# Four two-head bodies per turn of an attention loop, the first four written out ahead of it

## The chip, the cores and the metric

The kernel runs on one core of one Trainium2 chip. The metric is the device time of one execution in microseconds (us). The kernel before was timed three times and its median counts. Besides, one execution was recorded by the hardware profiler, and all rows below are of that one.

## What is computed

A small transformer layer over 8 batches of 1152 tokens (1024 of an image, 128 of text) of 128 channels, in three stages. The first makes tokens, normalises them and makes queries, keys and values for 8 heads of 16 dimensions. The second is an attention whose score is a product over the 16 dimensions, raised to the fourth power. The third is a projection and a feed-forward net. The attention, cut to its core:

```python
diff  = q[:, :, :, None, :] - k[:, :, None, :, :]
s     = sin(R * diff) / diff              # R where diff is near 0
score = prod(s, axis=-1)                  # over the 16 dimensions of a head
a4    = score ** 4
attn  = a4 / (sum(a4, axis=-1, keepdims=True) + 1e-6)
out   = einsum('bhqk,bhkd->bhqd', attn, v)
```

The kernel doesn't divide pair by pair. It writes the product of two dimensions as a matmul of 108 features, and the remaining smooth factor as the exponential of a polynomial, which is a matmul too. Eight pair products and one exponential are then multiplied up.

## The kernel before

There are 64 heads (8 batches of 8), and the attention stage (`fast_attention`) handles two heads in one **body**. A body has 27 **units** (`STEP`); a unit is a piece of 128 keys by 768 queries. Bodies are numbered 0 to 31.

Five engines work on it side by side. Each has its own instruction stream, and they keep in step by semaphores.

- PE (TensorE) fills three PSUM slots with `exponent_fill` (L744) and `pair_fill` (L753), and sums the weighted values with `weigh` (L770). In some units it also makes a part of the next heads' exponent features (`job_part`, L733).
- ACT (ScalarE) copies three slots of the *next* unit out of PSUM: `exponent_ahead` (L855, an exponential), `first_ahead` (L862) and `last_ahead` (L869). It then raises the unit before to the fourth power (L876, L880), with `split_high` (L848) in every third unit and `exponent_job` (L839) in some.
- DVE (VectorE) multiplies six slots into two running products, one instruction each (L973: six per unit). In every third unit it does `split_rest` (L951), and in some `exponent_job` (L943).
- POOL (GpSimd) does `join` (L1004), `complete` (L1010), and the features of later heads (L993, L998).
- SP (SyncE) issues all DMAs: features, powers, heads and values in, sums and features out.

The order within a body is written out by hand. What wraps it is the same on each engine: body 0 stands by itself, with constants in place of a loop register, and a loop over j from 1 to 31 runs the others:

```python
step(0, True)
with act.Fori(1, BH // 2) as j:
    step(j, False)
```

The loops stand at L705 (SP), L827 (PE), L924 (ACT), L982 (DVE) and L1031 (POOL). At the end of a turn each engine jumps back to its own loop's first instruction by itself. Inside the loop a wait's target is j times a constant plus a constant, so ahead of an instruction that waits stands a register instruction that works the target out, where body 0 has a constant. At the turn from one body to the next the order of units is the usual one: unit 26 of one body already prepares unit 0 of the next, and `head_ready` makes PE wait for the next head's features there, in body 0 too.

Of the kernel before, what the change touches and what calls it, by code (L numbers as in the profile page):

```python
# [39 lines left out]
BH = BATCH * HEADS  # L40
# [449 lines left out]
CHAIN_SLOTS, AHEAD_SLOT = (0, 2), 1  # L490
LANES = 32
UNITS = STEP
SECOND = KT
FREE = 2 * KT
GNORM = 1.0 / (GSCALE ** 2 * 9)
# [49 lines left out]
def fast_attention(nc, A, S):  # L545

    with ExitStack() as ctx:
# [43 lines left out]
        with nc.Block() as block:  # L591
            @block.sync
            def _(sp):
                flag = sp.value_load(S["flag"][0:1, 0:1], min_val=0, max_val=1)
                with sp.If(flag > 0):
# [106 lines left out]

                    load_pows(1, 1)
                    body(0, True)
                    with sp.Fori(1, BH // 2) as j:  # L705
                        body(j, False)
                    last_body = BH // 2 - 1
                    store_feat(last_body + 1, TILES - 1)
                    out_group(last_body, 2)
# [12 lines left out]
            def _(pe):  # L722
                flag = pe.value_load(S["flag"][0:1, 0:1], min_val=0, max_val=1)
                with pe.If(flag > 0):
# [99 lines left out]
                    pe.wait_ge(first_copied, 1)  # L824
                    pair_fill(0, PAIRS - 1, AHEAD_SLOT).then_inc(last_filled, 1)
                    step(0, True)
                    with pe.Fori(1, BH // 2) as j:  # L827
                        step(j, False)
                    for w in (-2, -1):
                        weigh(BH // 2, w)  # L830

            @block.scalar
            def _(act):
                flag = act.value_load(S["flag"][0:1, 0:1], min_val=0, max_val=1)
                with act.If(flag > 0):
# [69 lines left out]
                    def step(j, first):  # L905
                        for w in range(STEP):
                            u = STEP * j + w
                            exponent_ahead(u + 1, w + 1)
                            if (w - 2) % KT == KT - 1 and not (first and w < 2):
                                read_sums(*((j, w - 2) if w > 1 else (j - 1, STEP + w - 2)))  # L910
                            first_ahead(u + 1, w + 1)
                            if w % EVERY == 1:
                                split_high(j + 1, w // EVERY)
                            last_ahead(u + 1)
                            if not (first and w == 0):
                                square(u - 1, w - 1)
                            if w in JOBS:
                                ahead, side, i = JOBS[w]
                                exponent_job(2 * j + ahead, ahead % 2, side, i)
                            if not (first and w == 0):  # L920
                                square_again(u - 1, w - 1)

                    step(0, True)
                    with act.Fori(1, BH // 2) as j:  # L924
                        step(j, False)
                    square(STEP * BH // 2 - 1, -1)
                    square_again(STEP * BH // 2 - 1, -1)
                    read_sums(BH // 2 - 1, STEP - 1)

            @block.vector  # L930
            def _(dve):
                flag = dve.value_load(S["flag"][0:1, 0:1], min_val=0, max_val=1)
                with dve.If(flag > 0):
                    dve.wait_ge(consts_in, 16 * CONSTS)
                    for i, (a, b) in enumerate(((0, 2), (2, 5), (5, 6), (6, 3))):
                        nc.vector.tensor_scalar(r_[:, b:b + 1], r_[:, a:a + 1], r_[:, a:a + 1], None, ALU.mult).then_inc(scaled, 1)
                        dve.wait_ge(scaled, i + 1)
                    dve.memset(r_[:, 1:2], 0.0).then_inc(scaled, 2)

                    def exponent_job(h, par, side, i):  # L940

                        dve.wait_ge(high_made, JPH * h + NQ * side + i + 1)
                        nc.vector.scalar_tensor_tensor(ex[:, par, side, 1, i * QC:(i + 1) * QC], feat_ps[0:LROWS, 0:QC],  # L943
                                                       lift[:, side:side + 1], ex[:, par, side, 0, i * QC:(i + 1) * QC],
                                                       ALU.add, ALU.subtract).then_inc(job_done, 1)

                    def split_rest(g, tile):

                        slot = tile % SLOTS
                        dve.wait_ge(high, TILES * g + tile + 1)  # L950
                        nc.vector.scalar_tensor_tensor(part[:, slot, 1, :], uu[:, slot, :], GSCALE, part[:, slot, 0, :],  # L951
                                                       ALU.mult, ALU.subtract).then_inc(rest, 1)

                    for side in range(2):
                        for i in range(NQ):
                            exponent_job(0, 0, side, i)
                    for tile in range(TILES):
                        split_rest(0, tile)
                    exponent_job(1, 1, 0, 0)

                    def step(j):
                        for w in range(STEP):
                            u = STEP * j + w
                            for c in range(MULS):
                                if c == 0:
                                    dve.wait_ge(first_copied, u + 1)
                                elif c == 1:
                                    dve.wait_ge(joined, u + 1)
                                else:
                                    dve.wait_ge(chained, MULS * u + c - 1)  # L970
                                dve.wait_ge(chain_filled, MULS * u + c + 1)
                                limb = (prod, expo)[c % 2][:, w % RING]
                                nc.vector.scalar_tensor_tensor(limb, slots[:, CHAIN_SLOTS[c % 2], :, 0:QC], GNORM,  # L973
                                                               limb, ALU.mult, ALU.mult).then_inc(chained, 1)
                                if c == 5 and w in JOBS:
                                    ahead, side, i = JOBS[w]
                                    exponent_job(2 * j + ahead, ahead % 2, side, i)
                                if c == 5 and w % EVERY == 1:
                                    split_rest(j + 1, w // EVERY)

                    step(0)
                    with dve.Fori(1, BH // 2) as j:  # L982
                        step(j)

            @block.gpsimd
            def _(pool):
                flag = pool.value_load(S["flag"][0:1, 0:1], min_val=0, max_val=1)
                with pool.If(flag > 0):
                    def multiply(g, tile):

                        slot = tile % SLOTS
                        pool.wait_ge(uv_in[slot], 16 * (slot_sum(LOADS_OF, slot, TILES) * g + slot_sum(LOADS_OF, slot, tile + 1)))
                        nc.gpsimd.tensor_tensor(uu[:, slot, :], uu[:, slot, :], vb[:, slot, :], ALU.mult).then_inc(multiplied, 1)  # L993

                    def even(h, side):

                        pool.wait_ge(pows_in[side], 48 * (h + 1))
                        nc.gpsimd.tensor_tensor(evn[:, side, :], evn[:, side, :], odd[:, side, :], ALU.mult).then_inc(evened, 1)  # L998

                    def join(u, w):  # L1000

                        pool.wait_ge(exped, u + 1)
                        pool.wait_ge(last_copied, u + 1)
                        nc.gpsimd.tensor_tensor(expo[:, w % RING], expo[:, w % RING], last[:], ALU.mult).then_inc(joined, 1)  # L1004

                    def complete(u, w):

                        pool.wait_ge(joined, u + 1)
                        pool.wait_ge(chained, MULS * (u + 1))
                        nc.gpsimd.tensor_tensor(prod[:, w % RING], prod[:, w % RING], expo[:, w % RING], ALU.mult).then_inc(completed, 1)  # L1010

                    for side in range(2):
                        even(0, side)
                    for tile in range(TILES):
                        multiply(0, tile)
                    even(1, 0)
                    join(0, 0)

                    def step(j, first):
                        for w in range(STEP):  # L1020
                            if not (first and w == 0):
                                complete(STEP * j + w - 1, w - 1)
                            if w % EVERY == 0:
                                multiply(j + 1, w // EVERY)
                            join(STEP * j + w + 1, w + 1)
                            if w in EVENS:
                                ahead, side = EVENS[w]
                                even(2 * j + ahead, side)

                    step(0, True)  # L1030
                    with pool.Fori(1, BH // 2) as j:  # L1031
                        step(j, False)
                    complete(STEP * BH // 2 - 1, -1)


# [440 lines left out]
```

## Time and profile before

| | |
|---|---|
| median of 3 runs | 7802.99 us (7781.33 to 7840.06) |
| the profiled execution's own time | 7824.61 us |
| its span, first to last instruction | 7822.8 us |
| first stage, up to the attention's first unit | some 1089 us |
| attention units | 1089 to 7165 us |
| last stage | from there to the end |
| granted TensorE clock over the span | 0.856 of full speed |

A row of a waiting view says which engine and line waited, for what, and for how long. "Issue" there means that the engine waited for nothing that the profile shows: neither a semaphore nor an instruction before it. Rows with an engine name that ends in q are its sequencer: register instructions and branches, which don't count as busy.

### The profile page before, as it was taken

The page shows a single profiled execution, that of the slowest core. Times are in us where ns is not written, and L with a number is a line of the kernel's source. Part 1 is how long each engine was busy: PE and PEld are TensorE (multiplying, and loading weights), DVE is VectorE, ACT ScalarE, POOL GpSimd, SP SyncE. Part 2 cuts the span into 40 slices and gives each one's busy share as a digit, 9 for nine tenths or more (in the row PEclk, how much of TensorE's full clock was granted, in tenths as well). Part 3 has the DMA queues.
Part 4 walks back from the last instruction along what each step waited for, and adds up shares of the span by engine and source line. Part 5 has one row for each costly group of instructions (what it writes and reads, how often), then busy time and mean ns, then how long its engine had stood idle before and what let it go on. Part 6 is the DMA issues. An engine that isn't in the chain of part 4 may idle for free. (4 is left out here: it accounts for less than half of the span.)

```text
span 7822.8 us, 101117 instructions
## 1 busy us (share of the span) xinstructions
PE 5686.3 (73%) x25873; PEld 2393.6 (31%) x25873; DVE 6022.1 (77%) x6424; ACT 4378.3 (56%) x5647; POOL 4659.6 (60%) x2209
## 2 busy tenths in 40 slices
PE   1111048888888888888888888888888888886877
PEld 1110013333333333333333333333333333332555
DVE  4324149888888888888888888888888889897444
ACT  3224036666666666666666666666666666664111
POOL 1112137777777777777777777777777777774000
PEclk6555569999999999999999999999999999997666
DMA  6677654545545555555555454554555555554010
GB/s 149 169 178 191 191 154 150 152 151 152 153 151 156 151 156 156 154 151 155 154 155 152 152 155 153 156 154 151 154 149 152 154 153 155 152 159 137 19 28 21
DMA packets 303840, 1141.21 MB, mean 146 GB/s; under 512 B 36941, under 2 KB 67892, under 8 KB 288756
## 3 DMA queue, kind: packets, MB, share of 16 engines
q1 hardware_dynamic: 303220, 1133.75, 49.5%
q8 instruction: 290, 4.75, 0.2%
q14 instruction: 330, 2.70, 0.1%
HBM read 797.41 MB, written 343.39 MB: 146 GB/s over the span
## 5 line engine op out<-in xcount | busy, mean ns | idle before, releaser
L753 PE MATMUL f_slots<-f_wq,f_wk 108*128 108x384 f16 x13828 | 3163.6, 342 | 724.1 <-DVE f_prod L973 253.3
L973 DVE SCALAR_TENSOR_TENSOR f_prod<-f_slots,f_prod 128x768 f32<-128x768 f32 x2592 | 2461.0, 949 | 502.8 <-PE f_slots L753 399.8
L973 DVE SCALAR_TENSOR_TENSOR f_expo<-f_slots,f_expo 128x768 f32<-128x768 f32 x2592 | 2457.6, 948 | 157.5 <-PE f_slots L753 103.0
L1004 POOL TENSOR_TENSOR f_expo<-f_expo,f_last 128x768 f32<-128x768 f32 x865 | 1598.0, 1847 | 1560.8 <-ACT f_last L869 1560.8
L753 PEld LDWEIGHTS f_slots<-f_wq,f_wk 108*128 108x128 f16 x13828 | 1102.8, 101 | 2971.8 <-DVE f_expo L973 950.4
L1010 POOL TENSOR_TENSOR f_prod<-f_prod,f_expo 128x768 f32<-128x768 f32 x864 | 1814.2, 2100 | 17.1 <-DVE f_expo L973 16.8
L744 PE MATMUL f_slots<-f_ex 98*128 98x384 f16 x5190 | 1064.7, 344 | 157.2 <-issue 97.8
L869 ACT ACTIVATE f_last<-f_slots 128x768 f32<-128x768 f32 x865 | 698.6, 808 | 856.9 <-PE f_slots L753 856.9
L862 ACT ACTIVATE f_prod<-f_slots 128x768 f32<-128x768 f32 x865 | 701.0, 810 | 706.8 <-PE f_slots L753 704.5
L855 ACT ACTIVATE f_expo<-f_slots 128x768 f32<-128x768 f32 x865 | 692.6, 801 | 353.6 <-issue 285.9
L876 ACT ACTIVATE f_pow<-f_prod,f_r 128x768 f32<-128x768 f32 x864 | 803.6, 930 | 113.3 <-POOL f_prod L1010 113.3
L770 PE MATMUL f_av_ps<-f_pow,f_vv 128*17 128x384 f32 x3456 | 761.3, 520 | 113.2 <-ACT f_pow L880 112.5
L993 POOL TENSOR_TENSOR f_uu<-f_uu,f_vb 128x1152 f32<-128x1152 f32 x297 | 783.0, 2636 | 68.9 <-DMA f_vb<-s_ktrig 50.7
L880 ACT ACTIVATE f_pow<-f_pow 128x768 f32<-128x768 f32 x864 | 727.3, 842 | 15.2
L951 DVE SCALAR_TENSOR_TENSOR f_part<-f_uu,f_part 128x1152 f16<-128x1152 f32 x297 | 655.2, 2206 | 71.5 <-ACT f_part L848 71.5
L744 PEld LDWEIGHTS f_slots<-f_ex 98*128 98x128 f16 x5190 | 503.8, 101 | 603.2 <-issue 198.9
L733 PE MATMUL f_feat_ps<-f_odd,f_project 128*98 128x384 f32 x782 | 355.3, 538 | 290.2 <-POOL f_evn L998 284.8
L998 POOL TENSOR_TENSOR f_evn<-f_evn,f_odd 128x1152 f32<-128x1152 f32 x131 | 381.0, 2909 | 208.8 <-DMA f_evn<-s_qpows 184.6
L243 PE MATMUL a_tok_ps<-a_wtok,a_xT 29*128 29x128 f32 x128 | 30.2, 426 | 579.7 <-DMA a_xT<-in_xT 579.7
L437 POOL TENSOR_TENSOR a_pows<-a_pows,a_p 128x1152 f32<-128x1152 f32 x16 | 47.7, 2983 | 647.4 <-ACT a_p L388 621.9
L848 ACT ACTIVATE f_part<-f_uu 128x1152 f16<-128x1152 f32 x297 | 342.9, 1155 | 72.7 <-POOL f_uu L993 72.7
L733 PE MATMUL f_feat_ps<-f_evn,f_project 128*98 128x384 f32 x782 | 341.3, 519 | 0.0
(131 smaller groups left out, 3051.6 us busy)
## 6 DMA issues: line engine op xcount, KB each, us to landing
f_wq<-s_feat SPq DMA_DIRECT2D x195, 648.0 KB
f_wk<-s_feat SPq DMA_DIRECT2D x195, 648.0 KB
s_feat<-f_part SPq DMA_DIRECT2D x396, 288.0 KB, 4.3
f_uu<-s_qtrig SPq DMA_DIRECT2D x301, 216.0 KB
f_vb<-s_qtrig SPq DMA_DIRECT2D x301, 216.0 KB
f_uu<-s_ktrig SPq DMA_DIRECT2D x297, 216.0 KB
f_vb<-s_ktrig SPq DMA_DIRECT2D x297, 216.0 KB
f_odd<-s_qpows SPq DMA_DIRECT2D x66, 576.0 KB
```

What stands on the lines that cost most here:

```text
L733: mm = nc.tensor.matmul(feat_ps[0:LROWS, 0:QC], project[:, side, k, :], pows[:, side, i * QC:(i + 1) * QC], start=(k == 0), stop=(k == 1))
L744: mm = nc.tensor.matmul(slots[:, AHEAD_SLOT, k, 0:QC], ex[:, par, 1, b, kt], ex[:, par, 0, a, q], start=(n == 0), stop=(n == 2))
L753: mm = nc.tensor.matmul(slots[:, slot, k, 0:QC], wk[:, par, pair, kt], wq[:, par, pair, q], start=True, stop=True)
L770: nc.tensor.matmul(av_ps[LANES * k:LANES * k + VW, 0:QC], vv[:, par, tile, :], pow4[:, w % RING, k, :], start=(tile == 0), stop=(tile == K ...
L862: nc.scalar.activation(prod[:, w % RING], slots[:, AHEAD_SLOT, :, 0:QC], ACT.Copy, scale=GNORM).then_inc(first_copied, 1)
L869: nc.scalar.activation(last[:], slots[:, AHEAD_SLOT, :, 0:QC], ACT.Copy, scale=GNORM).then_inc(last_copied, 1)
L876: nc.scalar.activation(pow4[:, w % RING], prod[:, w % RING], ACT.Square, scale=r_[:, 3:4]).then_inc(squared, 1)
L880: nc.scalar.activation(pow4[:, w % RING], pow4[:, w % RING], ACT.Square).then_inc(squared, 1)
L973: nc.vector.scalar_tensor_tensor(limb, slots[:, CHAIN_SLOTS[c % 2], :, 0:QC], GNORM, limb, ALU.mult, ALU.mult).then_inc(chained, 1)
L993: nc.gpsimd.tensor_tensor(uu[:, slot, :], uu[:, slot, :], vb[:, slot, :], ALU.mult).then_inc(multiplied, 1)
L1004: nc.gpsimd.tensor_tensor(expo[:, w % RING], expo[:, w % RING], last[:], ALU.mult).then_inc(joined, 1)
L1010: nc.gpsimd.tensor_tensor(prod[:, w % RING], prod[:, w % RING], expo[:, w % RING], ALU.mult).then_inc(completed, 1)
```

## The change

On each of the five engines the first four bodies (0 to 3) are written out ahead of the loop, with constants. The loop then has 7 turns of four bodies each, for bodies 4 to 31, in place of 31 turns of one. The body number in it is `AT_ONCE * i + n`. What a body does, its order and its waits are the same, and so is all data. The program has eight copies of a body per engine in place of two.

```diff
+AT_ONCE = 4
...
                     body(0, True)
-                    with sp.Fori(1, BH // 2) as j:
+                    for j in range(1, AT_ONCE):
                         body(j, False)
+                    with sp.Fori(1, BH // 2 // AT_ONCE) as i:
+                        for n in range(AT_ONCE):
+                            body(AT_ONCE * i + n, False)
...
                     step(0, True)
-                    with act.Fori(1, BH // 2) as j:
+                    for j in range(1, AT_ONCE):
                         step(j, False)
+                    with act.Fori(1, BH // 2 // AT_ONCE) as i:
+                        for n in range(AT_ONCE):
+                            step(AT_ONCE * i + n, False)
```

PE, DVE and POOL have the same edit as ACT.

## Rows read from the trace of the kernel before

**Rows 1.** The page's first part: busy time of each engine.
```profile
PE 5686.3 (73%) x25873; PEld 2393.6 (31%) x25873; DVE 6022.1 (77%) x6424; ACT 4378.3 (56%) x5647; POOL 4659.6 (60%) x2209
```

**Rows 2.** Waits over the span: total us, times, longest.
```profile
ACT f_expo L855 <- issue: 285.9, 30, 12.3
...
PE f_slots L744 <- issue: 97.8, 30, 6.3
...
DVE f_prod L973 <- issue: 78.8, 15, 5.6
```

**Rows 3.** Windows: length; PE, PEld, DVE, ACT, POOL busy (instructions); PEclk, DMA share, GB/s.
```profile
1088.95:1270.31 181.36, 157.16 (x744) 60.83 (x742) 167.97 (x183) 121.49 (x159) 136.94 (x67) 0.94 0.50 147
1270.31:6979.47 5709.16, 4747.37 (x22505) 1858.90 (x22504) 5069.24 (x5491) 3730.08 (x4860) 4201.23 (x2012) 0.93 0.51 153
1095.95:1262.13 166.18, 142.73 (x687) 54.47 (x686) 156.07 (x171) 113.60 (x148) 128.05 (x62) 0.96 0.49 145
3948.19:4112.52 164.33, 142.40 (x692) 55.39 (x690) 155.72 (x171) 114.40 (x150) 128.66 (x62) 0.96 0.50 153
```

**Rows 4.** The same view: three crossings between bodies, and units 16 and 17 of body 16.
```profile
1262.13:1276.08 13.95, 13.20 (x60) 5.89 (x60) 11.76 (x16) 9.29 (x13) 11.21 (x6) 0.88 0.40 155
1443.76:1470.26 26.50, 16.96 (x60) 7.06 (x60) 12.17 (x16) 10.03 (x14) 11.85 (x7) 0.68 0.54 160
6967.51:6990.88 23.37, 14.20 (x60) 5.93 (x60) 11.79 (x15) 9.39 (x13) 11.45 (x6) 0.78 0.54 158
4238.45:4255.30 16.85, 13.05 (x58) 4.99 (x57) 15.50 (x14) 9.78 (x13) 10.66 (x7) 0.90 0.27 97
```

**Rows 5.** Timeline of ACT at the first jump: start, duration, line, operation, [idle <-releaser].
```profile
1450.97 0.84 ACT L880 ACTIVATE f_pow<-f_pow 128x768 f32<-128x768 f32 x1
1461.80 0.81 ACT L855 ACTIVATE f_expo<-f_slots 128x768 f32<-128x768 f32 x1 [9.99 <-issue]
```

**Rows 6.** Timelines of DVE, then PE, then POOL at the same jump.
```profile
1457.43 0.96 DVE L973 SCALAR_TENSOR_TENSOR f_prod<-f_slots,f_prod 128x768 f32<-128x768 f32 x1 [5.57 <-issue]
...
1464.17 0.96 DVE L973 SCALAR_TENSOR_TENSOR f_prod<-f_slots,f_prod 128x768 f32<-128x768 f32 x1 [4.92 <-PE f_slots L753]
...
1462.67 1.46 PE L753 MATMUL f_slots<-f_wq,f_wk 108*128 108x384 f16 x4 [5.62 <-ACT f_expo L855]
...
1467.76 1.82 POOL L1004 TENSOR_TENSOR f_expo<-f_expo,f_last 128x768 f32<-128x768 f32 x1 [11.68 <-ACT f_last L869]
```

**Rows 7.** Branches at that jump (ACT, POOL), PE's over the span: ns min/median/max, first and last start.
```profile
L924 ACTq COMPARE_BRANCH  x1: 50/50/50, 1450.7 to 1450.7; - x1
L924 ACTq FUSED_REGOPS  x1: 50/50/50, 1456.9 to 1456.9; - x1
...
L1031 POOLq COMPARE_BRANCH  x1: 50/50/50, 1450.0 to 1450.0; - x1
L1031 POOLq FUSED_REGOPS  x1: 41/41/41, 1450.3 to 1450.3; - x1
...
L827 PEldq COMPARE_BRANCH  x31: 83/3431/6651, 1449.8 to 7163.0; - x31
```

**Rows 8.** DMA queues in 1449:1462 (first two rows) and in 1280:1440: packets, MB, share.
```profile
q8 instruction: 2, 0.03, 1.0%
q14 instruction: 4, 0.03, 0.7%
...
q8 instruction: 6, 0.10, 0.2%
q14 instruction: 8, 0.07, 0.1%
```

**Rows 9.** Longest wait on "issue" between 1276 and 1443, inside body 1.
```profile
PEld f_slots L753 <- issue: 7.4, 27, 1.3
```

**Rows 10.** Register instructions of the chain's waits on DVE over the span.
```profile
L971 DVEq ALU_OP  x4185: 40/40/40, 1270.3 to 7163.2; - x200
```

**Rows 11.** Waits of SP's queue over the span.
```profile
SPq L619 <- DVE f_part L951: 2402.7, 264, 21.2
```

More of the change, by code:

```diff
@@ L826, in _ @@
                     step(0, True)
-                    with pe.Fori(1, BH // 2) as j:
+                    for j in range(1, AT_ONCE):
                         step(j, False)
+                    with pe.Fori(1, BH // 2 // AT_ONCE) as i:
+                        for n in range(AT_ONCE):
+                            step(AT_ONCE * i + n, False)
                     for w in (-2, -1):
@@ L923, in _ @@
                     step(0, True)
-                    with act.Fori(1, BH // 2) as j:
+                    for j in range(1, AT_ONCE):
                         step(j, False)
+                    with act.Fori(1, BH // 2 // AT_ONCE) as i:
+                        for n in range(AT_ONCE):
+                            step(AT_ONCE * i + n, False)
                     square(STEP * BH // 2 - 1, -1)
@@ L981, in _ @@
                     step(0)
-                    with dve.Fori(1, BH // 2) as j:
+                    for j in range(1, AT_ONCE):
                         step(j)
+                    with dve.Fori(1, BH // 2 // AT_ONCE) as i:
+                        for n in range(AT_ONCE):
+                            step(AT_ONCE * i + n)
             @block.gpsimd
@@ L1030, in _ @@
                     step(0, True)
-                    with pool.Fori(1, BH // 2) as j:
+                    for j in range(1, AT_ONCE):
                         step(j, False)
+                    with pool.Fori(1, BH // 2 // AT_ONCE) as i:
+                        for n in range(AT_ONCE):
+                            step(AT_ONCE * i + n, False)
                     complete(STEP * BH // 2 - 1, -1)
```

## The prediction

> **What bounds the kernel now.** I read the busy shares first. DVE is the busiest engine, at 77% of the span, and PE comes next at 73% [rows 1]. No engine is full, so the question is where the rest of the time is. The list of waits answers part of it. ACT waited 285.9 us at L855, the first line of a unit, for nothing that the profile shows. It did so 30 times, 9.5 us each, and a loop of 31 turns jumps back 30 times. PE has 30 such waits at L744 (3.3 us each) and DVE 15 at L973 (5.3 us each) [rows 2].
>
> Next I cut the attention stage by units, taking DVE's first multiply of a unit as its start, and asked for windows. The inside of a body, from unit 1 to the start of unit 26, takes 164.33 us in body 15 and 166.18 us in body 0, which stands ahead of the loop; there DVE is busy 95% of the time, so inside a body DVE is close to the bound [rows 3]. The **crossing**, from unit 26 of one body to unit 1 of the next, tells the two apart. From body 0 into the loop nobody jumps, and it takes 13.95 us. With a jump it takes 26.50 us the first time and 23.37 us the last [rows 4]. These are the first and the last of 30 such crossings; read in the same way all thirty add up to 751.3 us, a mean of 25.04. The row over 30 bodies checks this: 5709.16 / 30 = 190.3 us a body, less an inside of some 165.3 (the mean of the two above), leaves 25.0 [rows 3].
>
> Third, the timelines at the first jump show how it comes about. ACT branches at 1450.7, its next register instruction runs at 1456.9 [rows 7], and its next activation starts at 1461.80 after 9.99 us of "issue" [rows 5]. DVE stands for 5.57 us on its own jump. PE then can't refill the slot that ACT has not emptied (5.62 us behind L855), DVE waits 4.92 us for PE, and POOL 11.68 us for ACT's `last` [rows 6]. So ACT's jump decides, and the other engines' stalls lie beside it or hang on it. While this goes on, code arrives: two packets on q8 and four on q14 within 13 us, where the 160 us inside the body had six and eight [rows 8]. The jump thus looks like a stop until the code at the loop's top is there again.
>
> The Trainium skill says the same of the cause ("Runtime: NRT & Kernel Launch", section "Instruction fetch mechanics"): code is read ahead in order, and a taken branch to code outside the two blocks held makes the engine wait for a fetch. The packets above agree.
>
> **The change, part by part.**
>
> *Jumps removed.* The loop has 7 turns in place of 31, so 6 jumps back in place of 30: 24 fewer. Each crossing that loses its jump should go from 25.04 us to what a crossing without one takes. Only one row shows that, 13.95 [rows 4], and I take it, since it is the same units with the same jobs and the same waits, `head_ready` included. 24 x (25.04 - 13.95) = 24 x 11.09 = **266 us** saved. Bounds: below, DVE's own work in that crossing, 11.76 us [rows 4], which no removed wait can undercut; that gives 24 x 13.28 = 319 us. Above, the worst pair of neighbouring units inside a body, 16 and 17, where a long DVE instruction pushes everything to 16.85 us [rows 4]; that gives 24 x 8.19 = 197 us. The clock is part of this and not extra: PE's granted clock is 0.68 of full speed over the jumping crossing and 0.88 over the other [rows 4], since PE idles at the jump and then gets the lower level, 1.2 GHz, for a while.
>
> *Jumps that stay.* Six remain, and I cost them as today. The loop's top falls elsewhere in the code, so a jump may need one fetch or two; the 30 of today lie between 22.4 and 31.0 us a crossing, which for six is -16 to +36 us. POOL is a new payer: its branch today goes on after 0.3 us (1450.0 to 1450.3) [rows 7], probably because its body is short enough to be still there, and four bodies won't be. If it then stands some 6 us like ACT's first stop (1450.7 to 1456.9), that hides in the 11.68 us for which it waits on ACT anyway [rows 6]; uncovered it is 6 x 6 = 36 us at most.
>
> The Trainium skill has a rule that speaks against the change here ("Advanced Engine Details and Errata", section "ISA Cache"): TensorE holds 128 KB of code, four times what others hold. By it a PE body of 750 weight loads, 750 matmuls and some 200 more instructions would just fit, its jump would be free today and dear after: 6 x 3.4 = 21 us less gain. The row contradicts it: PE's branch already takes 3.43 us in the median [rows 7] and q8 brings six packets inside one body [rows 8], so PE reads its code anew each turn. I go by the row.
>
> *Added.* No arithmetic, no DMA and no wait. Bodies 1 to 3 get constants, as body 0 has. Bodies 4 to 31 keep a register instruction per wait, 40 ns each on DVE, 4185 of them for the chain [rows 10]. Those cost nothing now: body 0, without them, is no faster inside than body 15 with them (166.18 against 164.33) [rows 3]. What hides them is that they run ahead, under the instruction before. If `4 * i + n` needed a second one, the chain's 162 waits a body would add 162 x 0.04 = 6.5 us a body with the cover gone, 181 us over 28 bodies; with the cover, nothing. I take nothing. SP issues the same DMAs in the same order and has 2402.7 us of waiting on DVE to spare [rows 11].
>
> *Straight code.* Four bodies in a row must be read on the fly. They are today: packets arrive inside the body [rows 8], and the longest "issue" wait of any engine there is 1.3 us [rows 9]. I take nothing.
>
> *What is late next.* In a crossing without jump DVE is busy 11.76 of 13.95 us, so DVE's chain bounds there as inside a body.
>
> *Sum.* 7824.61 - 266 = 7558.5 us against the profiled execution, a ratio of 0.966. On the median of the runs, 7802.99 (the profiled one lies 0.3% above it), this is **7538 us**.
>
> **The rivals.**
>
> *Half the gain.* The second stop in DVE's crossing, 4.92 us on PE [rows 6], might have its own reason, such as PE's work piled up at unit 0, and stay. Then a crossing takes 13.95 + 4.92 = 18.87 us, 24 x 6.17 = 148 us are saved, and the time is 0.981 x 7803 = 7655 us. Against it: PE waits there for ACT's L855, which waits for its code, and the crossing of body 0 has no such stop. 5%.
>
> *The change doesn't do what it says.* The stop could belong to the loop's top as such (the next head's features landing, `head_ready`), which the copies keep. Then it is 7803 us. For it: the next head's loads go out around the crossing. Against: body 0's crossing has the same waits and takes 13.95 us, and the releaser is "issue", no DMA. 4%.
>
> *Slower, by code that comes too late.* The four bodies and the peeled ones are read while the DMA engines are 51% busy with data [rows 3]. If reading ahead fails in the longer stretch, an engine stops at every new block as ACT does at the jump. It decides from 266 / 28 = 9.5 us a body on, about one stop of ACT's size (9.99 us [rows 5]). Two such stops a body give 28 x 2 x 9.99 = 559 us, and 7803 x (7558.5 + 559) / 7824.6 = 8095 us. For it: eight copies of the body replace two. Against: the straight stretch inside a body passes several blocks without a stop [rows 8, 9], and so does the entry into the loop [rows 4]. 4%.
>
> **How the numbers follow.** The forecast, with its bounds, has 87%. Bounds of a crossing alone give 7824.6 - 319 = 7505.6 and 7824.6 - 197 = 7627.6, on the median 7485 and 7607; the remaining jumps add -16 to +36. The three runs of before span 0.7%, so a median of a few runs can lie some 0.2% off: 16 us either way. Together 7453 to 7659 if all fall on one side; I take **7470 to 7640**, which leaves out the three rivals (13%) and the far ends. A change of 1% is about what a measurement here can tell from none. Faster by over 1% (below 7725): the forecast and half the gain, 92%. Within 1%: 4%. Slower: 4%.
>
> **What would show it.** ACT's "issue" wait at L855 should occur 6 times, near 60 us in all; a crossing without jump near 14 us, also within the loop; the inside of a body near 165 us; PE's clock over the attention stage above today's 0.93 [rows 3]; POOL's branch with a stop of some us, six times. I would be wrong if "issue" waits turned up inside bodies or at the borders of copies that have no jump, if crossings without jump stayed near 19 us, or if each of the six jumps cost far more than 31 us.

## The result

The changed kernel takes 7530.86 us in the median (7522.49 to 7554.75, 4 runs), against 7803.63 us before. The ratio is 0.965, 95% interval 0.961 to 0.969: 273 us or 3.5% faster. The forecast was 7538 us. The two profiled executions differ by more, 302 us, as the one of before lies above its median and the one of after below its own; the sums below are made on these two. Of e13 below, the one recorded execution took 14477 us against 7752 to 7805 us for its ten others; it is left out, and e13's crossings are not read.

### The profile page after: what moved, and what is told of

Read it like the earlier page. It is cut to its first block and busy times, and to the rows that moved or that the text cites. A ratio compares the mean times of both kernels' runs of the same rounds, so it can differ in the third digit from the quotient of the medians.

```text
span 7520.7 us, 98927 instructions
## 1 busy us (share of the span) xinstructions
PE 5556.8 (74%) x25873; PEld 2344.8 (31%) x25873; DVE 5993.3 (80%) x6424; ACT 4372.4 (58%) x5647; POOL 4668.3 (62%) x2209
## 5 line engine op out<-in xcount | busy, mean ns | idle before, releaser
L757 PE MATMUL f_slots<-f_wq,f_wk 108*128 108x384 f16 x13828 | 3108.9, 337 | 575.7 <-DVE f_prod L983 244.3
L983 DVE SCALAR_TENSOR_TENSOR f_prod<-f_slots,f_prod 128x768 f32<-128x768 f32 x2592 | 2458.9, 949 | 263.9 <-PE f_slots L757 230.4
L983 DVE SCALAR_TENSOR_TENSOR f_expo<-f_slots,f_expo 128x768 f32<-128x768 f32 x2592 | 2455.5, 947 | 138.7 <-PE f_slots L757 67.8
L1017 POOL TENSOR_TENSOR f_expo<-f_expo,f_last 128x768 f32<-128x768 f32 x865 | 1596.3, 1845 | 1237.4 <-ACT f_last L876 1237.4
L757 PEld LDWEIGHTS f_slots<-f_wq,f_wk 108*128 108x128 f16 x13828 | 1075.3, 99 | 2778.6 <-DVE f_expo L983 978.5
L1023 POOL TENSOR_TENSOR f_prod<-f_prod,f_expo 128x768 f32<-128x768 f32 x864 | 1826.1, 2114 | 28.3 <-issue 22.4
L748 PE MATMUL f_slots<-f_ex 98*128 98x384 f16 x5190 | 1044.9, 339 | 113.1 <-ACT f_last L876 56.4
L774 PE MATMUL f_av_ps<-f_pow,f_vv 128*17 128x384 f32 x3456 | 745.9, 511 | 138.9 <-ACT f_pow L887 137.6
L862 ACT ACTIVATE f_expo<-f_slots 128x768 f32<-128x768 f32 x865 | 692.6, 801 | 120.3 <-PE f_slots L748 99.8
L961 DVE SCALAR_TENSOR_TENSOR f_part<-f_uu,f_part 128x1152 f16<-128x1152 f32 x297 | 636.3, 2143 | 70.6 <-ACT f_part L855 70.6
L748 PEld LDWEIGHTS f_slots<-f_ex 98*128 98x128 f16 x5190 | 499.8, 100 | 542.2 <-issue 129.8
L1011 POOL TENSOR_TENSOR f_evn<-f_evn,f_odd 128x1152 f32<-128x1152 f32 x131 | 381.3, 2911 | 224.1 <-DMA f_evn<-s_qpows 200.9
L855 ACT ACTIVATE f_part<-f_uu 128x1152 f16<-128x1152 f32 x297 | 342.9, 1155 | 71.8 <-POOL f_uu L1006 71.8
L846 ACT ACTIVATE f_ex<-f_feat_ps,f_lift 98x384 f16<-98x384 f32 x391 | 223.5, 572 | 190.1 <-PE f_feat_ps L737 190.1
```

Of the source, the lines that this page charges most:

```text
L748: mm = nc.tensor.matmul(slots[:, AHEAD_SLOT, k, 0:QC], ex[:, par, 1, b, kt], ex[:, par, 0, a, q], start=(n == 0), stop=(n == 2))
L757: mm = nc.tensor.matmul(slots[:, slot, k, 0:QC], wk[:, par, pair, kt], wq[:, par, pair, q], start=True, stop=True)
L774: nc.tensor.matmul(av_ps[LANES * k:LANES * k + VW, 0:QC], vv[:, par, tile, :], pow4[:, w % RING, k, :], start=(tile == 0), stop=(tile == K ...
L862: nc.scalar.activation(expo[:, w % RING], slots[:, AHEAD_SLOT, :, 0:QC], ACT.Exp, scale=0.25 / LSCALE ** 2).then_inc(exped, 1)
```

## The profile after

The list of waits over the span (columns as in [rows 2]) has changed where the prediction looked. L862 is L855 of before, L748 is L744, L983 is L973, L1017 is L1004, L1023 is L1010 and L1011 is L998.

```profile
POOL f_evn L1011 <- DMA f_evn<-s_qpows: 200.9, 31, 103.1
...
PE f_slots L748 <- DMA f_vv<-s_v: 38.4, 17, 4.6
...
POOL f_prod L1023 <- issue: 22.4, 6, 4.1
...
PE f_slots L748 <- issue: 18.0, 6, 3.5
...
ACT f_expo L862 <- issue: 14.2, 3, 5.1
...
DVE f_prod L983 <- issue: 10.6, 2, 5.7
```

ACT's 285.9 us of "issue" are 14.2, and PE's 97.8 are 18.0 in the 6 jumps that are left. Two rows are new in size: POOL now stops at its own jump, 3.7 us each time, and PE waits for values (`f_vv`) 17 times, where before it did once, for 2.0 us:

```profile
PE f_slots L744 <- DMA f_vv<-s_v: 2.0, 1, 2.0
```

The windows of after answer to [rows 3, 4]: bodies 1 to 30 in whole, the inside of body 15, then four crossings: 0 to 1 and 6 to 7 without a jump, 7 to 8 and 11 to 12 with one.

```profile
1260.48:6692.54 5432.06, 4635.15 (x22501) 1819.27 (x22500) 5044.41 (x5491) 3724.40 (x4861) 4203.62 (x2011) 0.96 0.53 161
3811.39:3977.32 165.93, 142.19 (x691) 54.70 (x690) 154.67 (x170) 114.75 (x151) 129.37 (x63) 0.96 0.55 161
1254.77:1266.32 11.55, 10.80 (x56) 4.96 (x54) 11.53 (x15) 8.04 (x12) 9.51 (x5) 1.00 0.44 165
2338.11:2355.97 17.86, 14.23 (x60) 6.40 (x60) 12.00 (x15) 10.36 (x14) 13.09 (x7) 0.81 0.43 156
2519.27:2537.93 18.66, 15.06 (x60) 6.35 (x60) 11.89 (x15) 9.45 (x14) 11.57 (x7) 0.82 0.46 157
3244.20:3268.82 24.62, 16.31 (x60) 6.70 (x60) 12.05 (x16) 10.44 (x14) 13.21 (x7) 0.72 0.51 160
```

Thirty bodies take 5432.06 us where they took 5709.16: 181.1 a body in place of 190.3. Read in the same way as the crossings of before, all 31 of after give: 25 without a jump, 11.5 to 17.9 us, mean 14.19; six with one, 18.0 to 24.6 us, mean 20.69. The inside of a body is unchanged, a mean of 165.6 us before and 165.5 after. Crossings add up to 478.8 us, before to 765.3: 286.5 us less. The other 16 us of the 302 lie mostly at the two ends: 6.5 us ahead of the attention's first unit, which the change doesn't touch, and 6.3 us from the start of its last unit to the end of the kernel.

At a jump ACT's timeline shows one stop where before there were two in a row [rows 5], and POOL's shows a new one:

```profile
2526.11 0.84 ACT L887 ACTIVATE f_pow<-f_pow 128x768 f32<-128x768 f32 x1
2532.05 0.81 ACT L862 ACTIVATE f_expo<-f_slots 128x768 f32<-128x768 f32 x1 [5.10 <-issue]
...
2530.59 1.81 POOL L1023 TENSOR_TENSOR f_prod<-f_prod,f_expo 128x768 f32<-128x768 f32 x1 [3.70 <-issue]
```

So the jumps that stay became cheaper: 6.5 us over a crossing without one, where before it was 11.1. The experiments had to say why, and how much of the gain that is.

## The experiments

The theory: at a jump each engine stops until the code at its loop's top is there, and ACT's stop decides. The rivals were that the stop belongs to the loop's top and not to the jump, that the constants in the peeled bodies bring the gain, and that the stops of several engines add up. A kernel's crossings are taken from its trace as above.

| kernel | ratio to before, 95% interval | jumps (ACT's) | crossing with / without jump, us | inside, us |
|---|---|---|---|---|
| before | | 30 (30) | 25.0 / 13.9 | 165.6 |
| after | 0.965, 0.961 to 0.969 | 6 (6) | 20.7 / 14.2 | 165.5 |
| e1 | 0.978, 0.973 to 0.984 | 30 (6) | 19.8 / 13.9 | 164.4 |
| e2 | 1.000, 0.997 to 1.003 | 6 (30) | 25.3 / 13.1 | 164.3 |
| e3 | 0.979, 0.973 to 0.984 | 30 (30) | 19.7 / 14.0 | 164.5 |
| e4 | 0.978, 0.973 to 0.984 | 27 (27) | 20.2 / 14.5 | 165.1 |
| e10 | 0.995, 0.993 to 0.998 | 27 (27) | 25.2 / 16.6 | 164.8 |
| e5 | 0.965, 0.961 to 0.969 | 0 | - / 15.1 | 166.4 |
| e6 | 0.966, 0.962 to 0.970 | 6 (6) | 19.5 / 12.5 | 166.5 |
| e7 | 0.965, 0.961 to 0.969 | 0 | - / 12.5 | 167.7 |
| e11 | 0.958, 0.954 to 0.961 | 6 (6) | 18.9 / 12.3 | 165.7 |
| e12 | 0.953, 0.950 to 0.957 | 0 | - / 13.3 | 165.1 |
| e13 | 0.995, 0.993 to 0.997 | 30 (30) | not read | not read |

In e1 and e2 a crossing counts as one with a jump if any engine jumps there.

### Which engine's jump counts

**e1**: only ACT gets the change.

```diff
-                    with act.Fori(1, BH // 2) as j:
+                    for j in range(1, AT_ONCE):
                         step(j, False)
+                    with act.Fori(1, BH // 2 // AT_ONCE) as i:
+                        for n in range(AT_ONCE):
+                            step(AT_ONCE * i + n, False)
```

> Only ACT gets the change (four bodies written out, then 7 turns of four); SP, PE, DVE and POOL keep 31 turns of one body and their 30 jumps. Theory (each engine stops at its own jump until its code is there; ACT's two stops in a row, 10 us, are the longest, DVE's 5.6 us the next): 24 crossings lose ACT's stop but keep DVE's and PE's, so they fall from 25.0 us to about 13.95 + 5.6 = 19.5 us, 24 x 5.5 = 132 us less, ratio 0.983. Rival (ACT's jump is the only one that counts): the whole gain of the change, ratio 0.965. Rival (the stop is not the jump's but the loop top's, data or a head's features): no gain, 1.00.

**e2**: the same edit on SP, PE, DVE and POOL, with ACT left as it was.

> The mirror image: SP, PE, DVE and POOL get the change, ACT keeps 31 turns of one body. Theory: ACT's 10 us stop alone holds PE, and through it DVE and POOL, so crossings stay near 24 to 25 us: ratio 0.995 to 1.00, with ACT's 30 waits on issue still some 285 us. Rival (the stops of the engines add up, so that losing DVE's 5.6 us helps): crossings near 19.5 us, ratio 0.983.

e2 gains nothing: 24 jumps gone on four engines, and the crossings stay at 25.3 us. e1 gains 2.2%; the 24 crossings that lose ACT's stop take 20.1 us where 19.5 were expected. The lists of waits show why, first e1's:

```profile
PE f_slots L745 <- issue: 96.6, 30, 5.0
...
DVE f_prod L977 <- issue: 75.6, 15, 5.5
...
ACT f_expo L856 <- issue: 24.5, 5, 5.5
```

and here ACT's row in e2's list:

```profile
ACT f_expo L862 <- issue: 279.3, 30, 12.2
```

In e2 ACT alone still stops for 9.3 us, 30 times, and the others wait for it. In e1 PE and DVE still stop, for up to 5.0 and 5.5 us, and its crossings with a jump lie some 6 us above the 13.9 of the one without. So the stops lie beside one another: the longest counts, and removing the shorter ones alone is worth nothing. The theory stands in both; e1's ratio came out lower than the 0.983 expected, since the six jumps that ACT keeps are cheaper as well (18.8 us), and the inside was 1.2 us a body shorter. The two rivals with the whole gain in ACT, or none in it, fall.

### Why ACT's stop was twice as long

**e3**: the kernel before, with ACT's code moved.

```diff
+        pad = sb("f_pad", [P, 40])
...
+                    for n in range(40):
+                        nc.scalar.activation(pad[:, n:n + 1], r_[:, 0:1], ACT.Copy)
                     for side in range(2):
                         for i in range(NQ):
                             exponent_job(0, 0, side, i)
```

> The kernel before with all its 30 jumps; 40 tiny activations (one column each of a tile of their own, a value nobody reads) stand at the start of ACT's part of the attention stage, where ACT waits for the first features. They only move the place of ACT's loop in its code. Theory (code comes in blocks; ACT's loop top lies two instructions before the end of one, so that its jump waits for two fetches in a row): moved by 40 the top lies well inside a block and ACT waits for one fetch, 5 to 6 us in place of 10 at each jump; crossings fall from 25.0 to about 20.7 us (those of the changed kernel with a jump), 30 x 4.3 = 130 us, ratio 0.983. Rival (the stop has nothing to do with where the code lies): ACT's waits on issue stay at 9.5 us, ratio 1.00.

All 30 jumps are there, the program does 40 small instructions more, and the kernel is 2.1% faster. ACT's row in e3's list of waits:

```profile
ACT f_expo L856 <- issue: 101.0, 22, 5.1
```

and ACT's timeline in e3 at the first jump (start, duration, instruction, the wait ahead of it):

```profile
1445.85 0.84 ACT L881 ACTIVATE f_pow<-f_pow 128x768 f32<-128x768 f32 x1
1451.65 0.81 ACT L856 ACTIVATE f_expo<-f_slots 128x768 f32<-128x768 f32 x1 [4.96 <-issue]
```

The stop is 4.96 us where it was 9.99 [rows 5]. In the kernel before, ACT's first register instruction came 6.2 us after the branch [rows 7], a second one followed at once (1456.96), and the first activation came another 4.8 us later: two waits, with two instructions between them. That fits a top two instructions ahead of the end of a block of code. Moved by 40 instructions, the top lies elsewhere, and one wait is left. The rival (place doesn't matter) falls.

**e4**: peeling alone, which moves the loop as well.

```diff
-                    with act.Fori(1, BH // 2) as j:
+                    for j in range(1, 4):
+                        step(j, False)
+                    with act.Fori(4, BH // 2) as j:
                         step(j, False)
```

(and so on all five engines)

> Only the peeling: bodies 0 to 3 written out with constants on all engines, then a loop of 28 turns of one body, 27 jumps in place of 30. Theory (jumps count, not constants): 3 x 11 = 33 us less, ratio 0.996, unless ACT's loop top comes to lie elsewhere in a block, which by itself is worth up to 27 x 4.3 = 116 us (then 0.981); the timeline at the jumps tells which. Rival (the gain of the change comes of constants in place of registers in the peeled bodies): most of the gain, 0.97, with the crossings unchanged.

At 0.978 it is the second of the cases named, and the crossings with a jump, 20.2 us, tell that it is the place and not the constants: those without a jump are 14.5 us, and the inside of a body is 166.0 us in the four bodies with constants and 165.0 us in the 28 of the loop. By count of ACT's instructions in the trace, 282 to a body that is written out, its loop's top lies 3 x 282 = 846 further on than before.

**e10**: e4 with 50 such activations ahead, to bring the top back to the end of a block.

> The kernel with peeling only (27 jumps, measured at 0.978) with 50 tiny activations at the start of ACT's part, each a column of a tile that nobody reads. By a count of ACT's instructions the loop top of the peeled kernel lies 846 instructions later than that of the kernel before, and with 50 more 896, which is 7 x 128: the same place in a block of 128 instructions (8 KB, as the packets on q14 are), two before its end. Theory (blocks of 128): ACT's second stop comes back, its waits on issue are some 27 of 9.5 us, crossings with a jump go from 20 to 25 us, ratio to the kernel before 0.99. Rival (place in a block doesn't matter, or the blocks are of 256): waits of 5 us and 0.978 as without the 50.

ACT's row in e10's list of waits, and then its timeline in e10 at the first jump:

```profile
ACT f_expo L860 <- issue: 260.9, 27, 11.5
```
```profile
2007.06 0.81 ACT L860 ACTIVATE f_expo<-f_slots 128x768 f32<-128x768 f32 x1 [10.67 <-issue]
```

ACT's 27 waits are 9.7 us each again, crossings with a jump 25.2 us, and the gain is gone but for 0.5%. Fifty tiny instructions at the right place cost 1.7%. 846 and 50 make 896, which is 7 times 128 and no multiple of 256: a place that repeats every 256 instructions of ACT is ruled out, and one that repeats every 128 fits.

### What is late next

**e5**: no loop at all.

```diff
-                    with act.Fori(1, BH // 2) as j:
+                    for j in range(1, BH // 2):
                         step(j, False)
```

(and so on all five engines)

> All 32 bodies written out with constants on every engine: no loop and no jump. Theory (a jump costs its stop, straight code is read ahead in time however long): the six jumping crossings of the changed kernel (mean 20.7 us) become crossings without one (mean 14.2 us), 6 x 6.5 = 39 us less than the changed kernel, ratio to the kernel before 0.960. Rival (long straight code comes too late): waits on issue between bodies or inside them, ratio above that of the changed kernel, 0.97 or more.

A miss: 0.965, no better than the changed kernel. In its attention units the trace shows no wait on issue on ACT, DVE or POOL and one of 0.2 us on PE's matmuls, so long straight code is read in time, and the rival falls too. (PE's weight loads have such rows in every kernel; the long ones, up to 5.9 us in e5, fall in unit 7, beside the waits for values that follow.) What ate the gain is that crossings without a jump are 15.1 us, not 14.2, and the inside of a body 0.9 us longer. Two waits on transfers grew, by e5's list of waits: POOL's for powers from 200.9 us over the span in the changed kernel, and PE's for values from 38.4:

```profile
POOL f_evn L998 <- DMA f_evn<-s_qpows: 212.1, 28, 102.5
...
PE f_slots L744 <- DMA f_vv<-s_v: 56.9, 22, 5.5
```

In the changed kernel the cause of long crossings can be seen one by one. Of the 25 without a jump, the seven of 16.8 us and more are all those in which POOL's L1011, ahead of unit 26, waits over 2.3 us for its powers; in the others it waits 2.2 us or less. The crossing from body 6 to 7, POOL and then DVE:

```profile
2334.35 2.62 POOL L1011 TENSOR_TENSOR f_evn<-f_evn,f_odd 128x1152 f32<-128x1152 f32 x1 [3.94 <-DMA f_evn<-s_qpows]
...
2341.73 0.96 DVE L983 SCALAR_TENSOR_TENSOR f_expo<-f_slots,f_expo 128x768 f32<-128x768 f32 x1 [2.68 <-POOL f_expo L1017]
```

POOL's late feature product delays its `join` (L1017), and DVE waits for that. SP issues these powers behind the sums' stores and the values. **e6** and **e7** put them first, in the changed kernel and in e5:

```diff
                             if tile == 7:
+                                load_pows(2 * j + 3, 0)
                                 out_group(j, 1)
                                 load_v(2 * j + 2, j + 1, 0)
-                                load_pows(2 * j + 3, 0)
```

> The changed kernel, and on SP's queue at the eighth tile of a body the powers of the head after next are loaded ahead of the sums' stores and the values, in place of behind them; all else as it is. Theory (crossings without a jump take 11.5 to 13 us where POOL's L1011 gets its powers in time, and 16.8 to 17.9 us where it waits 2.3 us or more for them): loaded some 4 us earlier, POOL waits for them hardly at all and crossings without a jump fall from 14.2 to about 12.5 us, 25 x 1.7 = 43 us, ratio to the kernel before 0.960. Rival (the long crossings have another cause, and POOL's wait only goes with it): nothing, 0.965. Rival (what is pushed back, values and sums, becomes late in turn): slower than the changed kernel.

> Both edits: no loop, and the powers loaded first. If both theories hold the gains add up: 31 crossings of about 12.5 us are 388 us where the changed kernel has 479, 91 us less, ratio to the kernel before 0.953.

Half right: crossings without a jump fell to 12.5 us in both, as the theory has it, and the times didn't move (0.966 and 0.965). The inside of a body grew by 1.0 and 2.2 us. A body that starts earlier meets the next late transfer: in unit 8 PE waits for the second head's values, up to 7.0 us at a time in e7, in total 75.1 us in e6 and 114.8 us in e7 against 38.4 in the changed kernel. PE starts on unit 8 while DVE is still in unit 7, so it is DVE's unit 7 that grows, from a mean of 7.1 us before and 8.0 in the changed kernel to 9.0 in e6 and 10.3 in e7. e7's row in the list of waits, then one such wait in PE's timeline of e7:

```profile
PE f_slots L744 <- DMA f_vv<-s_v: 114.8, 31, 7.0
```
```profile
1683.48 0.80 PE L744 MATMUL f_slots<-f_ex 98*128 98x384 f16 x2 [6.00 <-DMA f_vv<-s_v]
```

**e11** (on e6) and **e12** (on e7) also issue these values ahead of the same tile's feature loads:

```diff
                             else:
                                 store_feat(j + 1, tile - 1)
+                            if tile == 1:
+                                load_v(2 * j + 1, j, 1)
                             load_uv(*((j + 1, tile + 2) if tile + 2 < TILES else (j + 2, tile + 2 - TILES)))
...
                                     out_group(j - 1, 2)
-                                load_v(2 * j + 1, j, 1)
```

> The changed kernel with two orders on SP's queue altered: the powers of the head after next ahead of the sums' stores and the values (as in e6), and the values of a body's second head ahead of the feature loads of the same tile, in place of behind them. Theory (with the jumps gone the values come too late for unit 8, where PE waits for them and unit 7 grows from 7.0 to 8 to 14 us; that is where the gain of e6 went): PE's waits on the values vanish, the inside of a body falls from 166.5 to about 163.5 us and crossings without a jump stay near 12.3 us; some 110 us less than the changed kernel, ratio to the kernel before 0.951. Rival (the queue is full, and what is put first only makes something else late): 0.965, with waits on other transfers.

> The same two orders with all bodies written out and no jump. Theory: inside 163.5 us, 31 crossings of about 12.4 us, some 155 us less than the changed kernel, ratio to the kernel before 0.945. Rival (a full queue): 0.965 as without.

PE's waits for values in e11's list of waits, and then in e12's:

```profile
PE f_slots L749 <- DMA f_vv<-s_v: 1.8, 1, 1.8
```
```profile
PE f_slots L745 <- DMA f_vv<-s_v: 17.0, 6, 4.3
```

Both gain now, 0.958 and 0.953 against 0.965, if less than the 0.951 and 0.945 expected: the waits for values fall to 1.8 us (e11) and 17.0 us (e12) and unit 7 is 7.0 us in every body of both, but the inside fell to 165.7 and 165.1 us and not to 163.5. Part of what unit 7 gave went in unit 25, which takes 8.3 us (e11) and 8.8 us (e12) where it took 7.5 in the changed kernel; its cause was not looked for. The rival (a full queue) falls in its strong form. e12, at 7442 us, is the fastest of all, 0.5% below e11's 7480 us. What the last six jumps alone are worth can't be read from this: all crossings together are 10 us shorter in e12 than in e11, and the insides of its 32 bodies another 20 us.

**e13**: both orders in the kernel before.

> The kernel before, with its 30 jumps, with the same two orders. Theory (at each jump everybody stops for 10 us while the transfers go on, so nothing is late there: PE waits on values once, POOL 35 us in all on powers, mostly hidden behind the jump): ratio 0.995 to 1.00. Rival (the earlier loads help whatever the loop): 0.98 or below.

0.995: the orders bring 0.5% in the kernel before, where PE waited for values once, for 2.0 us. With the change in they bring 0.8% (e11, 0.958 against 0.965), and without a loop 1.2% (e12 against e5, 0.953 against 0.965). Where these 0.5% come from was not separated.

## Why the prediction was right, and where not

- **The jump is a stop for code.** Right. ACT's waits on issue went with the jumps, entering or passing between copies costs nothing, and e5 has 31 crossings without a stop. e3 against before, and e10 against e4, show by ACT's place alone that it is code; the small extra tile can't be the cause, as e3 has it and is faster, and e10 has it and is slower. POOL's branch, which went on after 0.3 us [rows 7], takes 5.3 us now that four bodies stand in its loop (branch at 2525.1, next instruction at 2530.4). The Trainium skill's rule from "Runtime: NRT & Kernel Launch" ("Instruction fetch mechanics"), that a taken branch out of the blocks held makes the engine wait for a fetch, agrees with these two rows.

```profile
L1046 POOLq COMPARE_BRANCH  x1: 50/50/50, 2525.1 to 2525.1; - x1
L1046 POOLq FUSED_REGOPS  x1: 61/61/61, 2530.4 to 2530.4; - x1
```

- **24 crossings from 25.04 to 13.95 us, 266 us.** Right in size: 24 x (25.04 - 14.19) = 260 us.
- **The jumps that stay, -16 to +36 us.** Missed: 6 x (25.04 - 20.69) = 26 us less. The prediction said that a jump may need one fetch or two, but took the bounds from 30 jumps that all needed two on ACT. With one, ACT's stop is about as long as DVE's: in the changed kernel's first jump both start again within 0.2 us (ACT at 2532.05, DVE at 2532.21). e1's 24 crossings, in which ACT doesn't jump at all, take 20.1 us, so the other engines' stops are enough for what is left. ACT's row shows it too: six waits near 60 us in all were foretold, and 14.2 us in three came. That the forecast lay so near is partly luck. On the two profiled executions the gain was 302 us and not 266: 26 us more from here, 6 us less from the removed jumps, and 16 us that the sum doesn't have. On the medians it was 273 us, as the profiled execution of before lies 0.3% above its median and that of after 0.1% below.
- **POOL as a new payer, hidden.** It pays (3.7 us of waiting at L1023, six times, 22.4 us in all). Whether any of it is on the path isn't separated: POOL's cover shrank with ACT's stop, which the prediction had counted on staying at 11.68 us. In e4, where POOL's loop is still short and ACT's top lies in the same place, a crossing with a jump takes 20.2 us against 20.7 here; the six here range from 18.0 to 24.6 us, so a cost of this size can't be told from none.
- **Registers and constants cost nothing.** Right: e4's inside is 165.1 us with constants in four bodies, and the inside of after is as that of before.
- **Straight code is read in time.** Right, up to all 32 bodies (e5).
- **DVE's chain is what is late next.** Half wrong. In the short crossings DVE is busy 11.53 of 11.55 us. In the long ones POOL's powers are late, and in unit 8 the values: transfers that the stops at the jumps had covered. Their cost is what keeps e5 to e7 from gaining: with the loads in time, e11 and e12 gain.
- **The rivals.** The half gain (a stop on PE with a reason of its own) would have left crossings near 19 us; they are 14.2. The loop's top as such is ruled out by e1 and e3, code that comes too late by e5.
- **PE's clock.** As foretold, the granted clock over the thirty bodies rose from 0.93 to 0.96 of full speed.

How the 3.5% divide: the same jumps, with ACT's loop top elsewhere, cost 19.7 us (e3) and not 25.0. So of the 10.9 us that each removed jump brought, 5.3 could be had by moving code and 5.5 only by removing jumps. The same division can be read from the ratios: 2.1% in e3, and the rest to 3.5%.

## What to carry to other kernels

Here a loop's jump stopped ACT, DVE and PE; POOL's short body went on at once, and its turn of four bodies stopped too. The stops ran side by side, and the longest set the price: price a jump as the crossing with it less one without, from the trace. Look at how many stops in a row the longest engine has. Where it had two, moving its loop's top was worth about as much as halving the jumps would be (5.3 of 10.9 us each). Any edit ahead of a loop may move its top by chance, so a difference of 2% between two versions can be that alone, as between before and e3. When such regular pauses go, look for the transfers that they had covered: here the order of two loads was worth 0.5% before, 0.8% behind the change and 1.2% without any jump.

## What the runs showed of the hardware

- From a taken branch to the engine's next instruction it took 5.0 to 6.4 us on ACT and DVE (30 jumps before) and 5.0 to 5.7 us on POOL (6 jumps after), and 3.4 us in the median on PE [rows 7]; in e6 and e11 some of DVE's and POOL's took less, down to 2.6 us. Where ACT's loop top lay two instructions ahead of its second stop, that stop was of about the same length as the first (9.99 us of idle time in all before, 4.96 us in e3).
- On ACT a place that repeats every 128 instructions fits all runs; e10 was built on that and came out as foretold. ACT's times alone would fit some shorter repeats too, 64 for one, but the packets on q14 (8 KB each: 8 of them are 0.07 MB [rows 8]) speak for 128: in e5, which has no jump, 230 of them brought the 30,417 instructions that the trace has of ACT, DVE, POOL and SP, 132 to a packet.
- PE read its code anew in each turn before, though a body of it is only about 1,700 instructions (an estimate: 750 matmuls and 750 weight loads by [rows 3], and some 200 others). It had 290 packets on q8 over the span, and with 24 jumps fewer 232, while q14 went from 330 to 354, which fits POOL's longer turn being read anew too. The rows of after:

```profile
q8 instruction: 232, 3.80, 0.2%
q14 instruction: 354, 2.90, 0.1%
```
